# The order of the stages on the five queues of a fused transformer block

## The diff under test

Only the five strings of ORDER are exchanged. Each holds the same letters as often as before. The same instructions run with the same waits between stages; the counts that the semaphores of the PSUM banks are waited for follow from the order. Of the letters, on TensorE: k warm, T transposes of the normalized half row, q and V the products for q, k and v, s scores, v values, w transposes of weights, p projection, x transposes of the quantized input, g gate, u up, h transposes of the quantized hidden tile, d down. On ScalarE n is the first LayerNorm, s the exponential, v the spreading of v into its padded layout, b absolute values of weights; on VectorE a is the statistics of the first LayerNorm, W and c the rounding of the weights.

```diff
 
 ORDER = {
     "pe": (
-        "kTkTkkqqVVrmqssqssTovsvsrTvssvqssqssvvrVsvvssVssvsvrsvvsswwwssvvsqrvssqvssvssvswsvssvssTTvssvwwv"
-        "vrssVVssqvvssqssvwwssvwwwssvwssvpvvrsspssqvssvsqssvsvTssxvssvgurgTssvvugssugsvvssVssvvssuxssvsvh"
-        "rVhvvssqdsshgssvvhugvvrsspssdssvvquvvrsspssgqqssvvurgvssuxvsshhgvvssurgssvvdvvssusvvshhgrssvvdss"
-        "vvuvssvrgssvvuxssvvhhvssvgrssvvupvvssgussvvdhhrssvvgdvvssughvvssuhvvssxrpssvvgugussvvdhhssvvgvvs"
-        "sdurgvvssusvvshhvvsspxssvvrgugussvvdvssvhhvvssgugsvvsuvvdxhhgugudphkhgukkgudhhkxdguguhhgugukkkch"
+        "kTTkkkqqrVVmssqssqTvssvrTssvvoqssqssvvVrsvsvVssvsswvwrsvswvssqsvsvrssvqTvssvssvswsvssvssvsvsTrws"
+        "svvwVqssvsqwvssVwssvwwssvwwssvsvrpssvvpssqsvvssqssvsxTvssgssvvTurgssvvugssugsvvssVssvussvshhssvv"
+        "Vxvvrssdssqhssvvgrhssvvupssgdssvvqugrssvvqssupssvvrgqvssuxvsshhgssvvugrssvvdssvvuhssvvhgrssvvdss"
+        "vvuvssvrgssvvuxvssvhhvssvrgssvvugvvsspussvvdrhhssvvgdvvssughssvvuvvssxhprgssvvugussvvdssvvhhvssv"
+        "rgudvvssghussvvhxpssvvguvvssrgdvvssuhvssvhvssvgvssugvuvvdxhkhgugudpkhhgkugdukhhxdguguhhkgcugukkh"
         "hddhhd"),
     "act": (
-        "nTTqqnVVrvvvvqssqssTssrTbssssybqsqsVrsbyssVsvvsvsrvbsysswswwsnsqrbssyssqssbsssswssTssTwwrybssVss"
-        "VqbssqsswwsswsswwsswrnysslssqssxssssqssXlTgssgTrssyxssggassssssssXVvssvharhVyssqssvhgsshvryssssg"
-        "lssrqxssysgsavvqqssgrssXysslhhassrggsysssssrhhvagyssxssssvgrssyXssssrhhagsysssgsslhhrayssgssgxhs"
-        "shssXrasygsgslshhassxgssgyrsssshhassXssrgglyssxsshhassggssyXahhggahghlgxhhXagghhagghahhh"),
+        "nTTqqVnVrvssqssqTssTbrssyvssbqvvsqsrVssbyssVsvwvsvrvssbyssnsswqbrwssyssssqssbswsssTssTwrswbsysVs"
+        "qsqbssVwsswwsswsswsrwnsslsysqsxssvsqsXssslTgssrTgsyssxgasgsssVvssvsssahhssVrsysXssqshvsghryssgss"
+        "lssqxrvvgssssayqssgvrqssXsshyhlassggrsyssshsxsharyssssgssrgsysXsshhsvsagrsysgsssslhrhyassgssxhgs"
+        "ssXshragyssglssasshssrhgyxssghshsXassgssrglyssxsshasshgsgsyXhahggahhglgxhhXagghaghghhahh"),
     "dve": (
-        "amiTTaqqMqarrOqcTTWcrWcqWqcrWwwwcrWayycqWqnwcTTyyrwwWcWqqnwwwwwwprtplxFtqyXqQlggurxusTyyTXgguous"
-        "QhohryqndghhrnuyptgdlxqrXusptgqqogruuQshrhlggouxdyushhgoyryrndXguunQshrhoguptgusydrhhlogdyxuXhgu"
-        "ysQrhopgtugusldhhxonXgydngruushhoyprQytgngulxdusXhhoygguusdyQohhnuusdptohhluxuXDdsQdouuseouusofH"
+        "amiTTaqqrMqqTcTWrcOWyqqcrWacwrWcwwyWcqrayWqrcwTTwnwyWcqqWwwwwnwptwrpFlyxXyqtqQlgTxrugusgTuXygous"
+        "hohnrQdyqrhgnhuptdglxqrXyusgoqpurtqguQshhlygroxuydgusrhyhodXgugnrusQhrhgunygyoputysdhhlrogdxnuXh"
+        "gusrQyhptguogusldxhrohyndguXghushyQrpotgunglxdusyXohhgugusydQhohunusdptohhluxduXDsQedouusouufsoH"
         "dddR"),
     "pool": (
-        "nnatssssssssssssssnssssssssssnsssssssssssssssssspsssssssssseellssdxssssssssssssssssssdosxshsssss"
-        "sohssssressssslsrssesssdsoxsshlssssssopsshssssrossdsxsrsshessssssowlhssssssssrohssrdxsssseosshlr"
-        "ossssdssrhxssseoshslsssrssdssosshssxroherolhrohohrrr"),
+        "nnatsssssssssssssssssssnsssssssssspsnsssssssssssssssssssssesselsdsssxsslssssssssseodsxssssshssss"
+        "osshssrssssslsssssrdxsssseosshlssssssosshssssssdprosrxsssshessssswoshslsssssrssohrdsssxsessslsso"
+        "shosrsshrsdsxeoshsslssssrdssosshsssxroherolhrohohrrr"),
     "sp": (
-        "ooLssssosrSsssdrrysysssroyryweesssasrneyellrsssslryyessesrysesreytlsssrryasryssryseeyetnelrryyrr"
-        "teelyyeetrlyeedryeyteltftt"),
+        "ooLsssrsrssssyosrssySnwroarysyeesdsrseessllsyrssyersleyrsssyreersytslsssyryasresyrytesrleyernyre"
+        "etlreyeytlydereryyteelfttt"),
 }
 
 
```

## What the kernel has to compute

```python
x = L0_attn_x                                   # (16, 1024, 256)
mod = (_silu(L0_c) @ L0_wmod).reshape(L0_c.shape[0], 6, 1, -1)
...
h = _layernorm(x, axis=-1) * (1 + ca) + sa
x = x + ga * _L0_attn_ref(h, L0_attn_w_attn, L0_attn_b_attn, L0_attn_w_proj, L0_attn_b_proj)
h = _layernorm(x, axis=-1) * (1 + cb) + sb
x = x + gb * _L0_ffn_ref(h, L0_ffn_w_gate, L0_ffn_w_up, L0_ffn_w_down)
...
# attention: softmax(q k^T / 4, causal) v, then w_proj
# feed-forward, xq, wq, hq rounded to the FP4 grid with a scale for each block of 16:
    gate = fp4_linear(x, w_gate)
    y = fp4_linear(x, w_up)
    h = jax.nn.silu(gate) * y
    return fp4_linear(h, w_down)
```

## Baseline

| what | number |
| --- | --- |
| three timed runs | 367.96, 368.73, 370.81 us |
| the profiled execution, slowest core (core 0), its span | 367.4 us |
| spans of the eight cores | 359.5 to 367.4 us |
| mean granted TensorE clock of the cores | 0.976 to 0.994 of full speed |
| TensorE matmuls busy | 342.0 us, 93% |
| VectorE busy | 254.9 us, 69% |
| ScalarE busy | 251.1 us, 68% |
| GpSimd busy | 204.5 us, 56% |
| chain that ended last, on TensorE | 60% of the span |

### Its profile

One profiled execution on the slowest core, in us unless ns is written; L12 is line 12 of the kernel. 1 busy time (PEld: TensorE's weight loads), 2 busy tenths in 40 slices (PEclk: granted clock), 3 DMA queues, 4 the chain that ended last, 5 costly groups with the idle time before them and its releaser, 6 DMA issues.

```text
span 367.4 us, 8028 instructions; the slowest of 8 cores (359.5 to 367.4 us)
## 1 busy us (share of the span) xinstructions
PE 342.0 (93%) x2713; PEld 238.3 (65%) x2713; DVE 254.9 (69%) x530; ACT 251.1 (68%) x387; POOL 204.5 (56%) x325
## 2 busy tenths in 40 slices
PE   7999897998999999998988999899999999989993
PEld 7987453425454375676656776687867767888872
DVE  6552886678856566645956873988897897788760
ACT  1354988999798988975758688576686784443310
POOL 8143446323133616694576777687739927772540
PEclk9998999999999999999999999999999999999999
DMA  7958636537228005241543423001102000200001
GB/s 174 278 149 195 130 69 125 135 110 188 47 60 204 11 2 104 45 89 31 127 106 92 88 39 94 8 4 31 42 5 64 19 10 5 64 3 29 2 9 60
DMA packets 27575, 27.97 MB, mean 76 GB/s; under 512 B 8678, under 2 KB 19588, under 8 KB 27524
## 3 DMA queue, kind: packets, MB, share of 16 engines
q1 hardware_dynamic: 27524, 27.36, 30.7%
HBM read 10.30 MB, written 2.11 MB: 34 GB/s over the span
## 4 chain that ended last, share of the span: by engine, by line
PE 60%; DVE 9%; POOL 9%; ACT 9%; issue 8%; DMA 2%; SPq 2%; ACTq 0%; DVEq 0%; POOLq 0%
PE psW L1812 25%; PE psY L1875 12%; PE psS L1855 8%; ACT prob L1313 5%; POOL prob L1130 3%; PE psS L1734 3%; PE psW L1935 3%; PE psW L1887 2%; PE psW L1925 2%; DMA recip_row<-y_recip 1%; SPq L1008 1%; DVE arena L1566 1%; POOL rstd L1156 1%; DVE arena L882 1%; DVE by_blocks L867 1%
## 5 line engine op out<-in xcount | busy, mean ns | idle before, releaser
L1313 ACT ACTIVATE prob<-psS 128x1024 f32<-128x1024 f32 (+2 forms) x160 | 143.5, 945 | 30.1 <-PE psS L1855 18.3
L1130 POOL TENSOR_SCALAR_AFFINE_SELECT prob<-prob 128x128 f32<-128x128 f32 (+1 forms) x176 | 62.6, 386 | 64.2 <-ACT prob L1313 63.8
L1875 PE MATMUL psY<-prob,v_ones 128*17 128x256 f32 (+1 forms) x960 | 78.5, 426 | 7.0 <-POOL prob L1130 6.4
L1812 PE MATMUL psW<-wgu,xqT 128*128 128x352 f32 x384 | 71.2, 331 | 3.5 <-DVE xqT L1598 2.1
L1812 PEld LDWEIGHTS psW<-wgu,xqT 128*128 128x128 f32 x384 | 60.8, 188 | 11.6 <-issue 6.1
L1855 PE MATMUL psS<-qst,kst 64*128 64x256 f32 (+1 forms) x480 | 62.0, 351 | 1.9 <-ACT prob L1313 1.8
L1855 PEld LDWEIGHTS psS<-qst,kst 64*128 64x128 f32 x480 | 35.3, 185 | 39.8 <-issue 19.7
L1875 PEld LDWEIGHTS psY<-prob,v_ones 128*17 128x17 f32 x960 | 19.2, 96 | 36.9 <-POOL prob L1130 14.6
L872 DVE SCALAR_TENSOR_TENSOR arena<-arena,by_blocks 128x704 f32<-128x704 f32 (+1 forms) x30 | 28.2, 941 | 1.0
L1196 POOL TENSOR_TENSOR arena<-arena,h_scales 128x64 f32<-128x64 f32 (+1 forms) x30 | 26.5, 883 | 2.4
L1812 PE MATMUL psW<-hT,wqkv 128*128 128x512 f32 x96 | 27.0, 421 | 0.6 <-DVE hT L1522 0.6
(11 more groups left out here) (152 smaller groups left out, 523.3 us busy)
## 6 DMA issues: line engine op xcount, KB each, us to landing
kst<-parts_k SPq DMA_DIRECT2D x48, 128.0 KB, 2.5
qst<-parts_q SPq DMA_DIRECT2D x48, 128.0 KB, 2.6
x_norm<-x SPq DMA_DIRECT2D x4, 512.0 KB, 4.8
x_res<-x SPq DMA_DIRECT2D x8, 256.0 KB, 2.9
out<-x_res SPq DMA_DIRECT2D x8, 256.0 KB, 2.2
y_all<-y_raw SPq DMA_DIRECT2D x48, 32.0 KB, 2.0
y_all<-w_mod SPq DMA_DIRECT2D x1, 1024.0 KB, 13.6
rows<-mod_dram SPq DMA_DIRECT2D x4, 256.0 KB, 5.0
```

The costliest lines, as they stand in the source:

```text
L1130: ins = nc.gpsimd.affine_select(out=tile, in_=tile, compare_op=ALU.is_ge, fill=0.0, base=0, pattern=[[0, places], [1, P]], channel_multipl ...
L1313: nc.scalar.activation(weights(n, sg, g, kb, r), score_banks(n, sg, g, kb, r), ACT.Exp, scale=D ** -0.5).then_inc(exped, 1)
L1812: last = nc.tensor.matmul(out_ap, *((a, w) if weight_moves else (w, a)), start=(i == 0), stop=(i == len(todo) - 1))
L1875: last = nc.tensor.matmul(psY[j * M:j * M + D + 1, off:off + w], v_ones[:, kb, g * GH + j, :], weights(n, sg, g, kb, r)[:, t, i * w:(i + 1 ...
```

## Timing with the edit

Slower: a run takes 0.79% more time than it did.

The new order is slower. Its median is 372.82 us against 369.03 us of the kernel before, 22 runs each. The ratio is 1.0079, with a 95% interval of 1.0057 to 1.0100, or about 2.9 us.

The account below looks back on a forecast made before the run. TensorE was taken to bound the kernel, busy for 342.0 of 367.4 us. The terms summed as 368.7 - 0.65 (head wait) - 1.6 (recovered idle time) = 366.5 us, with a range of 362.0 to 370.5 us.

Parts of the forecast that it names:

- its sum: Whole kernel: 368.7 us less 0.65 us in the head and 1.6 us of recovered idle time gives 366.5 us.
- its idle time: Whole kernel: TensorE stands still for 25.4 us, its matmuls being busy for 342.0 of 367.4 us.
- its row: From 60 to 100 us: TensorE idle time of 3.29 us, with ScalarE nearly as full.
- the wait of ScalarE: In the head, ScalarE waits 0.66 us for the second transpose; q and k products would begin some 0.65 us earlier.
- the remaining 18.3 us of idle time: TensorE's 25.4 us idle, less 6.45 in the last stretch and 0.65 in the head; about 1.6 us recovered.
- the clock between 20 and 40 us: On this core 0.91, costing about 1.8 us; a shift could double the gain or take it away.
- Its case for the other side: Late VectorE or ScalarE stages add 3.7 us of TensorE idle time in the middle, head's 0.65 us kept: 371.8 us.

## Looking back

### Why the prediction was wrong

The forecast was 366.5 us, 2.2 us faster, with a range of 362.0 to 370.5 us. The median of the new kernel is 372.82 us; with the ratio of 1.0079 it is about 2.9 us slower than before, or 371.9 us. Both lie above the range. The forecast gave its largest chance, 0.53, to a change of less than 1%, and there the ratio fell, but its sum pointed to a gain.

The main cause is the order of the DMA queue. Four loads of together 1728 KB were put directly ahead of the four small copies that move one result of the products with v (a y_out) out of the buffer y_raw. The last of the copies had landed 10.1 us after the first was issued, ScalarE waited 5.01 us for them, TensorE 5.15 us, and on core 0 its clock then ran at the lower of its two levels for 6.8 us. With those four loads spread again, and not one compute stage moved, the kernel took 368.34 us, ratio 0.9990; with the same loads put together in the old order, and nothing else changed, it took 373.53 us, ratio 1.0134.

- The forecast said that TensorE bounds the kernel, and that another order can win only from its idle time or from the clock. For the whole kernel this held, and it cuts both ways: the loss came from just these two. Between 60 and 100 us core 0 had 4.0 us more idle time, and a clock lower by 0.09, which is worth up to 3.6 us. But in this stretch it read its row wrongly: ScalarE was not nearly as full as TensorE but fuller, 37.38 us busy against 36.71 us in the kernel before. A wait of ScalarE for a DMA had no slack to go into there.
- It said that with the two first transposes side by side the wait of ScalarE goes, and that the products for q and k begin some 0.65 us earlier. About right. ScalarE's second copy of the transposed half row follows the first by 1.34 to 1.35 us on all cores (1.34 to 2.56 us before), and the first product of q and k starts 4.0 us behind the first of these copies in the median of the cores, before 4.5 us.
- It said that a tenth to a fifth of the remaining 18.3 us of idle time is recovered, and put 1.6 us into the sum. This is the step that failed. (A tenth to a fifth would be 1.8 to 3.7 us, so the sum does not follow its own words; this changes nothing in the outcome.) It treated idle time as a pool from which any new order draws a share, and it looked at the compute engines alone. The fifth string, the DMA queue, was not read. It showed the letters n, w, o and a (the loads of the norm rows, of w_down, of a half row of x and of the gate rows) close together ahead of a y (the copies), where before a single o stood, and the profile of the kernel before has the sizes and landing times of those loads (w_down 704 KB, 5.4 us). What came in place of a gain of 1.6 us is the hole between 60 and 80 us: TensorE busy for 13.80 us, before for 18.34 us.
- It said that the clock between 20 and 40 us may shift with the warm products, and can double the gain or take it away. Right that the clock counts, but it missed the place that made the loss. The clock of the head did fall further: between 20 and 40 us seven of eight cores had a clock of 0.83 or less, before two of eight (five of eight in another run with the old head). With the four loads spread it was seven of eight again, and that kernel was no slower than before, so this is not what made the loss. The fall that did came behind the stall near 70 us: with the loads spread all eight cores had a clock of 1.00 between 66 and 86 us, in the old order with the loads together all eight had 0.83.
- Its case for the other side was that compute stages queue behind one that is late, TensorE's idle time in the middle grows, and the time is 371.8 us. That this number is so near the 371.9 us is luck: what was late was a small copy in the DMA queue.

What the rest of the new order is worth without the stall was measured with the loads spread and the old order of the last stages put back: 365.52 us, ratio 0.9935, interval 0.9887 to 0.9984. That lies near the forecast, but it is another order than the one that was forecast, and no run shows that its gain comes from the terms of the sum.

### What to carry to other kernels

When an order of work changes, read the queue that issues the DMAs as closely as the engines: add up the bytes that stand ahead of every small copy that an engine waits for, and ask how long the buffer behind it can wait (here 9.0 us, while the copies took 10.1 us after they were issued). A bulk load without a near reader belongs behind such a copy, not ahead of it: w_down was moved behind it at no cost that shows. A stall of TensorE costs more than its own length when the clock falls behind it, so a gain of idle time elsewhere of the same length does not pay for it.

### What was not expected of the hardware

A gap of TensorE of about 2 us could be enough for the lower clock, and was not always: with the load of w_down alone moved behind the y_out copies, cores with gaps of 1.9, 2.3 and 2.4 us fell to it for 3.4 to 6.8 us, while in the new kernel a core with a gap of 2.6 us did not. And issuing itself could slow behind the bulk loads: the four y_out copies took 4.43 us to issue on core 0 and 2.4 to 4.5 us on the eight cores, against 2.4 to 2.5 us on all of them before.
